# A two-layer attention block on one core: three PSUM banks for the row-maximum products and two for the scores, in place of two and three

## The chip, the core and the metric

The kernel runs on one core of a Trainium2 chip. The metric is the device time of one launch in microseconds (us), lower is better; the median of several runs is compared. The core has a tensor engine (PE, whose weight loads are listed apart as PEld), a vector engine (DVE), a scalar engine (ACT), GpSimd (POOL) and a sync engine (SP) that issues most DMAs. Each engine works through its own instruction list in order; semaphores tie the lists together. Matmul results land in PSUM, which has eight banks of 128 x 512 float32; one product of this kernel fills one bank.

## The reference

Two layers on x of shape 4 x 512 x 256. Layer 0 is linear attention (8 heads): softmaxes of q over features and of k over tokens, k'v, then q times that. Layer 1, which the change touches, is ordinary attention with 16 heads of 16 features. Both end in the same block: layer norm, modulation by a conditioning vector, silu, output projection, residual.

```
xn = layer_norm(x, norm_w, norm_b)
q, k = xn @ q_w + q_b, xn @ k_w + k_b                  # (B, T, 16 heads, 16)
att = softmax(einsum('bnhl,bmhl->bnmh', q, k) + (1 - mask) * -1e6, axis=2)
v = (xn @ v_w + v_b) * mask
y = einsum('bnmh,bmhl->bnhl', att, v)
x = x + silu(layer_norm(y) * (1 + scale) + shift) @ out_w + out_b
```

## The kernel before

Layer 0 goes first, batch by batch. Layer 1 is a pipeline of five turns: `turn(pre, att_b, post)` prepares batch `pre` (norm, q, k, v), does the attention of batch `att_b` and finishes batch `post` (norm, output projection). Turn 0 prepares batch 0 while layer 0 ends; turns 1 to 4 do the attention of batches 0 to 3, and turn 4 has nothing left to prepare. Every turn is written out by hand as 16 steps `s`, and each step as four slots `hh` (or `n`); every engine has its own list in that order.

A step of the attention computes, for a group `g` of four heads and a block `m` of 128 keys, four score products (line 1325, called S0 to S3 below, one for each `hh`), keys on the partitions and all 512 queries along the free axis. ACT takes the exponential of each (line 662) into `probs`; PE multiplies them by v one step later (`weigh`, line 1341, called W: four products of the step before, eight matmul rows in the trace). The exponential needs the row maximum of each query first. For that the products of queries by keys are computed a second time, queries on the partitions (line 1296, `maximum`, called M0 to M3, one for each block of queries), and DVE reduces each over its 512 keys (line 976). These maxima run six steps ahead of the scores, into the next batch. The maxima of a group of heads are turned by PE (`turn_max`), copied by ACT (`take_max_row`, line 670) and sent by DMA into two rows of `q_stack`.

On PE a step is S0 M0, S1 M1, W, S2 M2, S3 M3; behind slots 0 and 2 stands the `side` work of the step (transposes, projections), behind M1 and W in steps 2, 6, 10 and 14 `turn_max`, and in steps 5, 9 and 13 `turn_o`. Steps 13 to 15 have no side work. In the last turn the maxima stop after step 9 and the side work after slot 0 of step 11; from there on a step is S0, S1, W, S2, S3 alone (with one `turn_o`, in step 13).

The banks before: `SCORES = 0` (0 to 2), `MAXIMA = 3` (3 and 4), `OUTPUT = 5`, `TURNED = 6`, `SIDE = 7`. A score product waits until the exponential of the one three before it is done, a maximum product until the reduction of the one two before it is done. A batch has 64 of each, numbered `u` and `i` from 0 for each batch. Since 64 is not a multiple of 3, score 0 of a batch takes the bank of score 63 of the batch before.

In turn 0 there are no scores; `keep_warm` issues one product of zeros (line 1100) behind each maximum, into bank 2, which waits for nothing.

Of the kernel before, what the change touches and what calls it, by code (L numbers as in the profile page):

```python
# [10 lines left out]
P = 128  # L11
# [5 lines left out]
G, HG = 4, 4  # L17
# [6 lines left out]
K_MAX = R_MAX  # L24
K_EXP = R_MAX + 2
PROBS = 2
# [6 lines left out]
ALU = mybir.AluOpType  # L33
ACT = mybir.ActivationFunctionType
AX = mybir.AxisListType
# [25 lines left out]
def build(nc, a, out):  # L61
    with ExitStack() as ctx:
        def sb(name, shape, dt=F32):
            return ctx.enter_context(nc.sbuf_tensor(name, shape, dt))
# [4 lines left out]
        def counted(name, per_batch):  # L69
            return Signal(sem(name), per_batch)  # L70
# [13 lines left out]
        probs = sb("probs", [P, PROBS, HG, T])  # L84
# [47 lines left out]
        q_stack = sb("q_stack", [P, H1, T], BF16)  # L132
        k_stack = sb("k_stack", [P, H1, T], BF16)
        v_sum = sb("v_sum", [P, NT, D])
        v1 = sb("v1", [P, NT, H1, 32])
        row_max = sb("row_max", [P, G, NT, HG])
# [23 lines left out]
        ps = ctx.enter_context(nc.psum_tensor("ps", [P, 8, 512], F32))  # L160
# [2 lines left out]
        mask1_scratch = nc.dram_tensor("mask1_scratch", (B, 3, T), BF16, kind="Internal").ap()  # L163

        SCORES = 0
        MAXIMA = 3
        OUTPUT = 5
        TURNED = 6
        SIDE = 7
# [54 lines left out]
        a_read = counted("a_read", G * HG * NT)  # L224
# [5 lines left out]
        probs_ready = counted("probs_ready", G * NT * HG)  # L230
# [15 lines left out]
        STEPS = G * NT  # L246
# [23 lines left out]
        def first(b):  # L270
            return isinstance(b, int) and b == 0
# [15 lines left out]
        def maxima_at(pre, att_b, s):  # L287


            if att_b is None:  # L290
                if FIRST_MAXIMA <= s < FIRST_MAXIMA + HG + 2:
                    return (pre, *divmod(s - FIRST_MAXIMA, HG))
                return (None, 0, 0)
            g, m = divmod(s + 2 + NT, HG)
            if g < G:
                return (att_b, g, m)
            return (pre, g - G, m)
# [5 lines left out]
        def rows_turned_at(pre, att_b, s):  # L303

            if att_b is None:
                return (pre if s == FIRST_MAXIMA + HG else None, 0)
            if s % NT != 2:
                return (None, 0)
            return (att_b, s // NT + 1) if s // NT + 1 < G else (pre, 0)
# [227 lines left out]
        def _(act):  # L537
# [116 lines left out]
            def exponential(b, s, hh):  # L654
                u = HG * s + hh
                act.wait_ge(s_ps.sem, s_ps.at(b, u + 1))

                if s >= PROBS:
                    act.wait_ge(probs_used.sem, probs_used.at(b, s - PROBS + 1))
                elif not first(b):  # L660
                    act.wait_ge(probs_used.sem, probs_used.at(b - 1, STEPS + s - PROBS + 1))
                nc.scalar.activation(probs[:, s % PROBS, hh, :], ps[:, SCORES + u % 3, :], ACT.Exp  # L662
                                     ).then_inc(probs_ready.sem, 1)

            def take_max_row(b, g):
# [79 lines left out]
        def _(dve):  # L745
# [226 lines left out]
            def maximum(b, g, m, n):  # L972

                i = (g * HG + m) * NT + n
                dve.wait_ge(a_ps.sem, a_ps.at(b, i + 1))
                nc.vector.tensor_reduce(row_max[:, g, n, m:m + 1], ps[:, MAXIMA + i % 2, :], AX.X, ALU.max  # L976
                                        ).then_inc(a_read.sem, 1)

            def split_max(b, g):
# [114 lines left out]
        def _(pe):  # L1094
            mm = nc.tensor.matmul
            def keep_warm(count, bank):


                for _ in range(count):
                    mm(ps[:, bank, :], zeros[:, 0:P], zeros[:, :], start=True, stop=True)  # L1100
# [182 lines left out]
                    b_project(B - 1, OUTPUT)  # L1283


            def maximum(b, g, m, n):

                h = g * HG + m
                if m == 0 and n == 0:
                    pe.wait_ge(stack_loaded[g].sem, stack_loaded[g].at(b, 3 * 16))  # L1290
                i = h * NT + n
                if i >= 2:
                    pe.wait_ge(a_read.sem, a_read.at(b, i - 1))
                elif not first(b):
                    pe.wait_ge(a_read.sem, a_read.at(b - 1, STEPS * HG + i - 1))
                mm(ps[:, MAXIMA + i % 2, :], q_stack[0:K_MAX, h, n * P:(n + 1) * P], k_stack[0:K_MAX, h, :],  # L1296
                   start=True, stop=True).then_inc(a_ps.sem, 1)

            def turn_max(b, g):
# [13 lines left out]
            def scores(b, s, hh):  # L1313

                g, m = divmod(s, NT)
                if m == 0 and hh == 0:
                    pe.wait_ge(max_loaded[g].sem, max_loaded[g].at(b, 32))
                u = HG * s + hh
                if u >= 3:
                    pe.wait_ge(probs_ready.sem, probs_ready.at(b, u - 2))  # L1320
                elif not first(b):

                    last_in_bank = max(v for v in range(STEPS * HG) if v % 3 == u)
                    pe.wait_ge(probs_ready.sem, probs_ready.at(b - 1, last_in_bank + 1))
                mm(ps[:, SCORES + u % 3, :], k_stack[0:K_EXP, g * HG + hh, m * P:(m + 1) * P], q_stack[0:K_EXP, g * HG + hh, :],  # L1325
                   start=True, stop=True).then_inc(s_ps.sem, 1)

            def weigh(b, s):

                g, m = divmod(s, NT)  # L1330
                if g == 0:
                    pe.wait_ge(v1_ready.sem, v1_ready.at(b, m + 1))
                if m == 0:

                    if g >= 1:
                        pe.wait_ge(o_copied.sem, o_copied.at(b, g))
                    elif not first(b):
                        pe.wait_ge(o_copied.sem, o_copied.at(b - 1, G))
                for hh in range(HG):
                    pe.wait_ge(probs_ready.sem, probs_ready.at(b, HG * s + hh + 1))  # L1340
                    last = mm(ps[32 * hh:32 * hh + 32, OUTPUT, :], v1[:, m, g * HG + hh, :], probs[:, s % PROBS, hh, :],  # L1341
                              start=(m == 0), stop=(m == NT - 1))
                last.then_inc(probs_used.sem, 1)

            def turn_o(b, g):
                pe.wait_ge(o_copied.sem, o_copied.at(b, g + 1))

                if g < G - 1:
                    pe.wait_ge(max_row_ready.sem, max_row_ready.at(b, g + 2))
                elif isinstance(b, int) and b == B - 1:  # L1350
                    pe.wait_ge(y1_done.sem, y1_done.at(b, G - 1))
                else:
                    pe.wait_ge(max_row_ready.sem, max_row_ready.at(b + 1, 1))
                for n in range(NT):
                    last = nc.tensor.transpose(ps[:, TURNED, n * P:(n + 1) * P], o_sb[:, g % 2, n * P:(n + 1) * P], ident)  # L1355
                last.then_inc(o_tp_ps.sem, 1)
# [54 lines left out]
            def turn(pre, att_b, post, beside=lambda s: None):  # L1411
                for s in range(STEPS):
                    beside(s)
                    b, g, m = maxima_at(pre, att_b, s)
                    for hh in range(HG):
                        if att_b is not None:
                            scores(att_b, s, hh)
                        if b is not None:
                            maximum(b, g, m, hh)
                            if att_b is None:  # L1420
                                keep_warm(1, 2)
                            elif first(att_b) and s < 2:

                                keep_warm(1, TURNED)
                        if hh == 0:
                            side(pre, post, s - 1, 1)
                            if att_b is not None and s in (5, 9, 13):
                                turn_o(att_b, s // NT - 1)
                            if post is not None and s == 1:
                                turn_o(post, G - 1)  # L1430
                        if hh == 1:

                            if att_b is not None and s >= 1:
                                weigh(att_b, s - 1)
                            if post is not None and s == 0:
                                weigh(post, STEPS - 1)
                        if hh == 1:
                            row_b, row_g = rows_turned_at(pre, att_b, s)
                            if row_b is not None:
                                turn_max(row_b, row_g)  # L1440
                        if hh == 2:
                            side(pre, post, s, 0)

            def last_post():
# [12 lines left out]
                for j in range(2):  # L1457
# [3 lines left out]
                    last.then_inc(tail["out"], 1)  # L1461

            layer1(pe, turn, last_b, last_post)


# [39 lines left out]
```

## Time and profile before

| | |
|---|---|
| median of 3 runs | 437.83 us (436.17 to 438.0) |
| the profiled execution: its own time | 438.88 us |
| its span, first to last instruction | 437.1 us |
| mean granted TensorE clock | 0.972 |
| busy: PE, DVE, ACT, POOL | 91%, 74%, 56%, 21% |

The span leaves 1.8 us of the profiled execution's time outside. The first scores of turns 1 to 4 start at 158.62, 224.17, 294.02 and 365.57 us of the span; turn 0 lies before them. A busy share is an average over all of it; what a bank is worth is read from the waits of single instructions.

### The profile page before, as it was taken

The page shows a single profiled execution, that of the slowest core. Times are in us where ns is not written, and L with a number is a line of the kernel's source. Part 1 is how long each engine was busy: PE and PEld are TensorE (multiplying, and loading weights), DVE is VectorE, ACT ScalarE, POOL GpSimd, SP SyncE. Part 2 cuts the span into 40 slices and gives each one's busy share as a digit, 9 for nine tenths or more (in the row PEclk, how much of TensorE's full clock was granted, in tenths as well). Part 3 has the DMA queues.
Part 4 walks back from the last instruction along what each step waited for, and adds up shares of the span by engine and source line. Part 5 has one row for each costly group of instructions (what it writes and reads, how often), then busy time and mean ns, then how long its engine had stood idle before and what let it go on. Part 6 is the DMA issues. An engine that isn't in the chain of part 4 may idle for free.

```text
span 437.1 us, 6482 instructions
## 1 busy us (share of the span) xinstructions
PE 396.9 (91%) x1937; PEld 181.7 (42%) x1937; DVE 322.1 (74%) x694; ACT 245.8 (56%) x431; POOL 89.6 (21%) x82
## 2 busy tenths in 40 slices
PE   5797989988968899999988999988999998989996
PEld 1347465754635323333423334522343542233334
DVE  4567979888376797767889877779787786898123
ACT  1143342615723046777576786666688657767742
POOL 7913113040333000143000341101115300100000
PEclk9598999999996999999999999998999999999999
DMA  8930000000346220236320137611024642000101
GB/s 221 373 108 2 24 0 11 13 1 1 119 135 182 73 75 1 71 118 206 120 74 2 47 101 218 195 34 41 1 73 147 203 134 75 1 2 1 50 0 48
DMA packets 25929, 36.08 MB, mean 83 GB/s; under 512 B 2153, under 2 KB 21033, under 8 KB 25905
## 3 DMA queue, kind: packets, MB, share of 16 engines
q1 hardware_dynamic: 24944, 34.87, 25.5%
q10 hardware_dynamic: 960, 0.92, 0.7%
q8 instruction: 12, 0.20, 0.2%
q14 instruction: 13, 0.10, 0.1%
HBM read 20.96 MB, written 14.69 MB: 82 GB/s over the span
## 4 chain that ended last, share of the span: by engine, by line
PE 65%; DVE 19%; ACT 6%; issue 6%; POOL 3%; DMA 1%; ACTq 0%; DVEq 0%; SPq 0%; POOLq 0%
PE ps L1341 13%; PE ps L1158 12%; PE ps L1325 10%; PE ps L1296 10%; DVE row_max L976 7%; PE ps L1144 5%; DVE xn_in L806 3%; PE ps L1129 3%; PE ps L1152 3%; DVE stats L783 2%; PE ps L1204 2%; ACT probs L662 2%; PE ps L1355 1%; DVE xn_mid L806 1%; POOL rstd L470 1%
## 5 line engine op out<-in xcount | busy, mean ns | idle before, releaser
L976 DVE TENSOR_REDUCE row_max<-ps 128x1 f32<-128x512 f32 x256 | 167.4, 684 | 45.8 <-PE ps L1296 45.1
L662 ACT ACTIVATE probs<-ps 128x512 f32<-128x512 f32 x256 | 142.0, 594 | 62.8 <-PE ps L1325 62.1
L1296 PE MATMUL ps<-k_stack,q_stack 99*128 99x512 bf16 x256 | 98.9, 386 | 7.5 <-DVE row_max L976 5.6
L1325 PE MATMUL ps<-q_stack,k_stack 101*128 101x512 bf16 x256 | 96.5, 383 | 5.0 <-ACT probs L662 5.0
L1341 PE MATMUL ps<-probs,v 128*32 128x512 f32 x512 | 70.9, 612 | 0.0
L1325 PEld LDWEIGHTS ps<-q_stack,k_stack 101*128 101x128 bf16 x256 | 24.5, 97 | 66.2 <-ACT probs L662 35.3
L1296 PEld LDWEIGHTS ps<-k_stack,q_stack 99*128 99x128 bf16 x256 | 25.1, 98 | 55.8 <-DVE row_max L976 38.2
L468 POOL TENSOR_TENSOR var_eps<-mean_var,eps_col 128x4 f32<-128x4 f32 x15 | 3.0, 199 | 185.8 <-DVE mean_var L790 185.8
L1158 PE MATMUL ps<-w_out,tanh_h 128*128 128x256 f32 x128 | 30.6, 380 | 0.2
L1158 PE MATMUL ps<-w_qv,xn_t 128*128 128x512 f32 x64 | 29.0, 594 | 0.0
L482 POOL TENSOR_TENSOR qk_rest<-qk,qk_part 128x1024 f32<-128x1024 f32 x8 | 17.1, 2136 | 57.5 <-ACT qk_part L577 57.5
L1100 PE MATMUL ps<-zeros 128*128 128x512 bf16 x81 | 27.7, 439 | 1.2 <-DVE zeros L753 1.2
L1158 PEld LDWEIGHTS ps<-w_out,tanh_h 128*128 128x128 f32 x128 | 24.1, 190 | 6.7 <-DVE tanh_h L816 1.8
L485 POOL TENSOR_TENSOR qk_part<-qk_rest,qk_part 128x1024 bf16<-128x1024 f32 x8 | 17.0, 2128 | 41.0 <-ACT qk_part L581 41.0
L552 ACT ACTIVATE xn_t<-ps,cols 128x512 f32<-128x512 f32 x16 | 12.0, 770 | 21.6 <-PE ps L1129 20.9
L588 ACT ACTIVATE probs<-probs,k_negmax 128x512 f32<-128x512 f32 x8 | 5.8, 722 | 26.4 <-DVE k_negmax L849 26.4
L1341 PEld LDWEIGHTS ps<-probs,v 128*32 128x32 f32 x512 | 11.2, 108 | 22.7 <-issue 19.1
L569 ACT ACTIVATE qk<-ps,cols 128x512 f32<-128x512 f32 x16 | 11.0, 687 | 16.8 <-PE ps L1144 16.8
L476 POOL TENSOR_TENSOR x<-x,vec 128x1024 f32<-128x1024 f32 (+1 forms) x8 | 18.9, 2362 | 0.0
L1129 PE MATMUL ps<-consts,xn_in 128*128 128x128 f32 x40 | 9.7, 329 | 10.1 <-DVE xn_in L806 10.1
L670 ACT COPY max_row<-ps 8x512 bf16<-8x512 bf16 x16 | 8.9, 558 | 17.2 <-PE ps L1309 17.2
L806 DVE TENSOR_SCALAR xn_in<-x,mean_var,rstd 128x256 f32<-128x256 f32 (+1 forms) x32 | 16.6, 566 | 2.5 <-POOL rstd L470 2.5
(113 smaller groups left out, 507.6 us busy)
## 6 DMA issues: line engine op xcount, KB each, us to landing
scratch<-qk_part SPq DMA_DIRECT2D x16, 384.0 KB, 2.9
q_stack<-scratch SPq DMA_DIRECT2D x16, 384.0 KB
k_stack<-scratch SPq DMA_DIRECT2D x16, 384.0 KB
scratch<-qk_part SPq DMA_DIRECT2D x16, 256.0 KB, 2.5
scratch<-qk_part SPq DMA_DIRECT2D x16, 128.0 KB, 1.8
x<-in_x SPq DMA_DIRECT2D x1, 1536.0 KB, 13.0
out<-x SPq DMA_DIRECT2D x3, 512.0 KB, 3.6
mask_wide<-in_mask_BxSx_fk SPq DMA_DIRECT2D x4, 256.0 KB, 3.1
```

Source lines behind the costliest of these rows:

```text
L476: nc.gpsimd.tensor_tensor(tokens_of(b), tokens_of(b), bias_out[:, layer:layer + 1, :].to_broadcast([P, NT, D]), ALU.add).then_inc(plus_rea ...
L482: nc.gpsimd.tensor_tensor(qk_rest[:, f, :, :], qk[:, f, :, :], qk_part[:, 0, f, :, :], ALU.subtract).then_inc(rest_ready.sem, 1)
L662: nc.scalar.activation(probs[:, s % PROBS, hh, :], ps[:, SCORES + u % 3, :], ACT.Exp).then_inc(probs_ready.sem, 1)
L806: nc.vector.tensor_scalar(xn[m][:, n, :], src[:, n, :], mean_var[m][:, n, 0:1], rstd[m][:, n:n + 1], ALU.subtract, ALU.mult).then_inc(xn_r ...
L976: nc.vector.tensor_reduce(row_max[:, g, n, m:m + 1], ps[:, MAXIMA + i % 2, :], AX.X, ALU.max).then_inc(a_read.sem, 1)
L1100: mm(ps[:, bank, :], zeros[:, 0:P], zeros[:, :], start=True, stop=True)
L1129: last = nc.tensor.transpose(ps[:, bank, n * P:(n + 1) * P], xn[i % 2][:, n, f * P:(f + 1) * P], ident)
L1144: last = mm(ps[:, bank, :], wt[:, half, o * P:(o + 1) * P], xn_t[1][:, half, :], start=(half == 0), stop=(half == KT - 1))
L1158: last = mm(out_cols, left[:, f, n * P:(n + 1) * P], wt[:, f, 0:width], start=(f == 0), stop=(f == KT - 1))
L1296: mm(ps[:, MAXIMA + i % 2, :], q_stack[0:K_MAX, h, n * P:(n + 1) * P], k_stack[0:K_MAX, h, :], start=True, stop=True).then_inc(a_ps.sem, 1)
L1325: mm(ps[:, SCORES + u % 3, :], k_stack[0:K_EXP, g * HG + hh, m * P:(m + 1) * P], q_stack[0:K_EXP, g * HG + hh, :], start=True, stop=True). ...
L1341: last = mm(ps[32 * hh:32 * hh + 32, OUTPUT, :], v1[:, m, g * HG + hh, :], probs[:, s % PROBS, hh, :], start=(m == 0), stop=(m == NT - 1))
```

## The change

Banks 0 and 1 are the scores', banks 2, 3 and 4 the maxima's. A score product now waits for the exponential of the one two before it, and a maximum product for the reduction of the one three before it. Since 64 is a multiple of 2 and not of 3, the batch boundary moves too: score 0 now waits for the exponential of score 62 instead of 63, and maximum 0 for the reduction of maximum 63 instead of 62. The maxima of a new batch begin at step 10 of a turn.

Bank 2 is no longer free in turn 0, so the product of zeros goes into the bank of the maximum that follows it, ahead of that maximum and behind its wait.

```diff
-        MAXIMA = 3
+        MAXIMA = 2
...
-                nc.scalar.activation(probs[:, s % PROBS, hh, :], ps[:, SCORES + u % 3, :], ACT.Exp
+                nc.scalar.activation(probs[:, s % PROBS, hh, :], ps[:, SCORES + u % 2, :], ACT.Exp
...
-                nc.vector.tensor_reduce(row_max[:, g, n, m:m + 1], ps[:, MAXIMA + i % 2, :], AX.X, ALU.max
+                nc.vector.tensor_reduce(row_max[:, g, n, m:m + 1], ps[:, MAXIMA + i % 3, :], AX.X, ALU.max
...
-            def maximum(b, g, m, n):
+            def maximum(b, g, m, n, warm=False):
...
-                if i >= 2:
-                    pe.wait_ge(a_read.sem, a_read.at(b, i - 1))
+                if i >= 3:
+                    pe.wait_ge(a_read.sem, a_read.at(b, i - 2))
                 elif not first(b):
-                    pe.wait_ge(a_read.sem, a_read.at(b - 1, STEPS * HG + i - 1))
-                mm(ps[:, MAXIMA + i % 2, :], q_stack[0:K_MAX, h, n * P:(n + 1) * P], k_stack[0:K_MAX, h, :],
+                    last_in_bank = max(v for v in range(STEPS * HG) if v % 3 == i)
+                    pe.wait_ge(a_read.sem, a_read.at(b - 1, last_in_bank + 1))
+                if warm:
+                    keep_warm(1, MAXIMA + i % 3)
+                mm(ps[:, MAXIMA + i % 3, :], q_stack[0:K_MAX, h, n * P:(n + 1) * P], k_stack[0:K_MAX, h, :],
...
-                if u >= 3:
-                    pe.wait_ge(probs_ready.sem, probs_ready.at(b, u - 2))
+                if u >= 2:
+                    pe.wait_ge(probs_ready.sem, probs_ready.at(b, u - 1))
                 elif not first(b):
 
-                    last_in_bank = max(v for v in range(STEPS * HG) if v % 3 == u)
+                    last_in_bank = max(v for v in range(STEPS * HG) if v % 2 == u)
...
-                            maximum(b, g, m, hh)
-                            if att_b is None:
-                                keep_warm(1, 2)
-                            elif first(att_b) and s < 2:
+                            maximum(b, g, m, hh, warm=att_b is None)
+                            if att_b is not None and first(att_b) and s < 2:
```

On PE, at step 5 of turn 0 and at the projection of layer 0 behind it (line 1158, `w_out`), the rows move as follows; 1296 (1299 after the change) is a maximum, 1100 a product of zeros, `a_read` the count of reductions done:

```order
-L1296 MATMUL ps<-k_stack,q_stack 128x512 [waits a_read]
-L1100 MATMUL ps<-zeros 128x512
-L1296 MATMUL ps<-k_stack,q_stack 128x512 [waits a_read]
-L1100 MATMUL ps<-zeros 128x512
-L1296 MATMUL ps<-k_stack,q_stack 128x512 [waits a_read]
-L1100 MATMUL ps<-zeros 128x512
+L1100 MATMUL ps<-zeros 128x512 [waits a_read]
+L1299 MATMUL ps<-k_stack,q_stack 128x512
+L1100 MATMUL ps<-zeros 128x512 [waits a_read]
+L1299 MATMUL ps<-k_stack,q_stack 128x512
+L1100 MATMUL ps<-zeros 128x512 [waits a_read]
+L1299 MATMUL ps<-k_stack,q_stack 128x512
 L1158 MATMUL ps<-w_out,tanh_h 128x256 [waits silu_ready0]
```

Each product of zeros has moved from behind its maximum to ahead of it and has taken over its wait. Elsewhere, in turns 1 to 4, no row moves on any engine; only what the waits count is another.

## Rows read from the trace of the kernel before

**Rows 1.** The page: the chain that ended last, share of the span by engine.
```profile
PE 65%; DVE 19%; ACT 6%; issue 6%; POOL 3%; DMA 1%; ACTq 0%; DVEq 0%; SPq 0%; POOLq 0%
```

**Rows 2.** Groups by line: busy us, mean ns of one, idle before and its releaser.
```profile
L976 DVE TENSOR_REDUCE row_max<-ps 128x1 f32<-128x512 f32 x256 | 167.4, 684 | 45.8 <-PE ps L1296 45.1
L662 ACT ACTIVATE probs<-ps 128x512 f32<-128x512 f32 x256 | 142.0, 594 | 62.8 <-PE ps L1325 62.1
...
L670 ACT COPY max_row<-ps 8x512 bf16<-8x512 bf16 x16 | 8.9, 558 | 17.2 <-PE ps L1309 17.2
```

**Rows 3.** Waits: engine, line, releaser, us in total, times, longest.
```profile
PEld ps L1296 <- DVE row_max L976: 38.2, 77, 1.6
PEld ps L1325 <- ACT probs L662: 35.3, 46, 1.4
```

**Rows 4.** Timeline (start, us), from W of step 13 to step 14, turn 2.
```profile
285.15 0.39 PE L1325 MATMUL ps<-q_stack,k_stack 101*128 101x512 bf16 x1
...
286.04 0.38 PE L1325 MATMUL ps<-q_stack,k_stack 101*128 101x512 bf16 x1
286.55 0.39 PE L1296 MATMUL ps<-k_stack,q_stack 99*128 99x512 bf16 x1
...
287.14 0.39 PE L1296 MATMUL ps<-k_stack,q_stack 99*128 99x512 bf16 x1
...
285.58 2.21 ACT L662 ACTIVATE probs<-ps 128x512 f32<-128x512 f32 x4 [0.94 <-PE ps L1325]
...
285.80 1.29 DVE L976 TENSOR_REDUCE row_max<-ps 128x1 f32<-128x512 f32 x2 [0.22 <-PE ps L1296]
```

**Rows 5.** Timeline of one step of the last turn without maxima.
```profile
414.06 0.82 PE L1325 MATMUL ps<-q_stack,k_stack 101*128 101x512 bf16 x3
414.48 2.06 ACT L662 ACTIVATE probs<-ps 128x512 f32<-128x512 f32 x4 [0.48 <-PE ps L1325]
...
415.13 0.39 PE L1325 MATMUL ps<-q_stack,k_stack 101*128 101x512 bf16 x1 [0.26 <-ACT probs L662]
...
415.45 1.21 PE L1341 MATMUL ps<-probs,v 128*32 128x512 f32 x8
```

**Rows 6.** Timeline, step 14 of turn 2 to the start of turn 3.
```profile
290.28 0.38 PE L1325 MATMUL ps<-q_stack,k_stack 101*128 101x512 bf16 x1
290.46 1.52 ACT L662 ACTIVATE probs<-ps 128x512 f32<-128x512 f32 x3
...
294.02 0.39 PE L1325 MATMUL ps<-q_stack,k_stack 101*128 101x512 bf16 x1 [0.92 <-ACT probs L662]
```

**Rows 7.** Timeline, turn 0, steps 5 and 6.
```profile
144.34 0.39 PE L1296 MATMUL ps<-k_stack,q_stack 99*128 99x512 bf16 x1 [0.66 <-DVE row_max L976]
...
144.78 3.61 PE L1158 MATMUL ps<-w_out,tanh_h 128*128 128x256 f32 x16
...
142.33 0.68 DVE L976 TENSOR_REDUCE row_max<-ps 128x1 f32<-128x512 f32 x1
...
149.04 4.86 DVE L976 TENSOR_REDUCE row_max<-ps 128x1 f32<-128x512 f32 x8
```

**Rows 8.** Timeline, turn 2: reduction of M3 of step 9, M0 of step 10.
```profile
268.15 0.69 DVE L976 TENSOR_REDUCE row_max<-ps 128x1 f32<-128x512 f32 x1 [0.61 <-PE ps L1296]
268.17 0.38 PE L1296 MATMUL ps<-k_stack,q_stack 99*128 99x512 bf16 x1
```

**Rows 9.** Timeline, waits of PE in turns 2 and 4.
```profile
257.91 0.38 PE L1325 MATMUL ps<-q_stack,k_stack 101*128 101x512 bf16 x1 [0.50 <-ACT probs L662]
...
263.15 0.39 PE L1296 MATMUL ps<-k_stack,q_stack 99*128 99x512 bf16 x1 [0.30 <-DVE row_max L976]
...
383.56 0.39 PE L1296 MATMUL ps<-k_stack,q_stack 99*128 99x512 bf16 x1 [1.10 <-DVE row_max L976]
```

**Rows 10.** Windows of turns 2 and 3: length, PE PEld DVE ACT POOL busy (x), PEclk, DMA share, GB/s.
```profile
225.20:295.00 69.80, 66.16 (x354) 27.31 (x354) 57.28 (x119) 49.98 (x90) 13.42 (x10) 1.00 0.32 100
295.00:366.50 71.50, 67.77 (x353) 27.53 (x352) 57.09 (x119) 50.17 (x91) 13.42 (x10) 0.98 0.32 97
```

More of the change, by code:

```diff
@@ L1318, in scores @@
                 u = HG * s + hh
-                if u >= 3:
-                    pe.wait_ge(probs_ready.sem, probs_ready.at(b, u - 2))
+                if u >= 2:
+                    pe.wait_ge(probs_ready.sem, probs_ready.at(b, u - 1))
                 elif not first(b):
-                    last_in_bank = max(v for v in range(STEPS * HG) if v % 3 == u)
+                    last_in_bank = max(v for v in range(STEPS * HG) if v % 2 == u)
                     pe.wait_ge(probs_ready.sem, probs_ready.at(b - 1, last_in_bank + 1))
-                mm(ps[:, SCORES + u % 3, :], k_stack[0:K_EXP, g * HG + hh, m * P:(m + 1) * P], q_stack[0:K_EXP, g * HG + hh, :],
+                mm(ps[:, SCORES + u % 2, :], k_stack[0:K_EXP, g * HG + hh, m * P:(m + 1) * P], q_stack[0:K_EXP, g * HG + hh, :],
                    start=True, stop=True).then_inc(s_ps.sem, 1)
```

## The prediction

> **What bounds the kernel now.** I read first the chain that ended last: 65% of it is PE and 19% DVE [rows 1], so time comes out where PE stands idle. PE idles at products that wait for a free bank. The groups by line say what frees one: a reduction takes 684 ns alone, an exponential 594 ns, and both engines sit idle before them for 45 and 63 us in all [rows 2]. The waits say how often: the weight load of a maximum waited for DVE 77 times, 38.2 us, that of a score for ACT 46 times, 35.3 us [rows 3]. A weight load waits early, under the product before it, so these sums are more than PE lost; but they show that both rings bind, about equally. A bank is taken from one and given to the other.
>
> Then I read single steps on the timeline. In a step without side work, counted from S2 at 285.15, the products would follow each other by 0.22 us. S0 of the next step stands at 0.89, but M0 only at 1.40 and M1 at 1.99: each 0.05 behind the end of a reduction, since the two reductions run from 0.65 to 1.35 and to 1.94 [rows 4]. So DVE holds PE here, with 0.29 us before M0 and 0.15 before M1, and ACT does not: its first exponential starts at 0.43. In the last steps of the last turn, without maxima, S1 waits 0.26 us for the first exponential of its step although it has three banks [rows 5].
>
> **Delays used below.** All from [rows 4, 5]: product start to exponential 0.42, exponential 0.60 (in a row 0.55, from 2.21 for four), its end to the waiting product 0.05; the same for a reduction with 0.70 and 0.60. So with two banks a score needs 0.42 + 0.60 + 0.05 = 1.07 us after the score two before it, and 0.54 more for the one behind.
>
> **1. The last steps of the last turn, no maxima: a loss.** Before: S2, S3, S0 at 0, 0.22, 0.44, S1 at 1.07, W at 1.39 [rows 5]. After: S2 0, S3 0.22, S0 must wait for the exponential of S2, 1.07; S1 for that of S3, which ACT starts at 0.97 and ends at 1.56, so 1.61; W at 1.93. That is +0.53 us, in each of the four steps whose W is 12 to 15. Nothing hides it, since DVE has no work there. In one of them ACT first copies `o_sb`; I allow 0.17 more for it, an estimate between nothing (PE's `turn_o` covers it) and 0.5: 4 x 0.53 + 0.17 = **+2.3 us**.
>
> **2. Steps with maxima and no side work: nearly even.** M0 and M1 lose their waits. But S0 now waits until 1.07 and S1 until 1.61, and M1 stands at 1.83 in place of 1.99 [rows 4]: only -0.17. The maxima's ring wins 0.44, the scores' ring takes back 0.27. Where ACT copies `max_row` (558 ns, [rows 2]) between S2's and S3's exponential, S3's ends near 2.0 and S1 is late at 2.04: +0.25 (step 2 to 3 of turns 1 to 3, 6 to 7 of turn 1, 10 to 11 of turn 1, 2 to 3 of turn 4).
>
> **3. The batch boundary of the maxima: a new wait.** At step 10 of turns 1 to 3 M0 takes bank 0, which M3 of step 9 has just filled. In turn 2 that reduction runs from 268.15 to 268.84 and M0 stood at 268.17 [rows 8]; it will stand at 268.89: +0.72 us, and nothing later in steps 10 to 13 has slack, since side products fill PE. It is so in turns 2 and 3. In turn 1 step 10 is without side work; there M0 goes from 1.40 to 1.99 by [rows 4], and W is +0.43 late.
>
> **4. The batch boundary of the scores: a wait moved.** S0 of a turn waited 0.92 us for the exponential of the last score before it [rows 6]; now it waits for the last but one. But in step 14 ACT has the `max_row` copy and a v copy before S3's exponential, which starts at 290.46 [rows 6] and ends at 291.06; S1 of step 15, at 290.28 before, must now stand behind it at 291.1, +0.83. Carried through steps 14, 15 and 0 the two come to about +0.14 for each of the three boundaries.
>
> **5. Steps 5 to 9 of turns 2 and 3.** Here ACT and DVE do the long operations of the norm and of the splitting. PE waited 0.30 us (0.46 of delay) for DVE at 263.15 and 0.50 (0.65 of delay) for ACT at 257.91 [rows 9]. The first goes, and I allow as much for a like one in step 5, a little less because DVE is behind there: -0.8. The second gets worse: S0 hung on the exponential that ended at 257.86, the first behind a tanh and a cast; with two banks S3, which stood three slots ahead, hangs on it and S0 on the next one, 0.4 later. Steps 6 and 7 have such a lateness of 0.2 once. Together about -0.2 for a turn.
>
> **6. Turn 0 and the product of zeros: a gain.** In step 5 M2 and M3 waited for DVE; M3 stood at 144.34, the projection of layer 0 behind it at 144.78 [rows 7]. With three banks the fourth product there waits for the reduction that starts at 142.33 and ends at 143.01, not for the one behind it. Zeros ahead of the maximum delay the chain by one product, 0.22, in which DVE waits: 142.33 + 0.22 + 0.68 + 0.05 = 143.28, zeros and M3 0.44, projection at 143.72: -1.05 us. What follows is DVE without a break (8 reductions in 4.86 us, [rows 7]), so all of it moves forward, and the first norm of turn 1 with it. If the zeros cost DVE one product more, or the DMA of the first maxima lands late, -0.5 is left; if the zeros are hidden, -1.27.
>
> **7. Steps 0 to 2 of turns 1 to 3, and the head of turn 4.** In the former PE waits for DVE's statistics, POOL and the normalised tiles; nothing is won or lost. In turn 4 the 1.10 us wait of M3 at 383.56 [rows 9] is for a reduction stuck behind a norm; a third bank takes 0.9 of it at W5, but DVE then sets the pace, and behind the tanh on ACT the scores give it back: about -0.1 at step 9.
>
> **The sum.** Turn 0 -1.05. Turn 1: copies 3 x 0.25 less 0.06, boundary 0.43, free steps -0.25, scores' boundary 0.14: +1.0. Turns 2 and 3: 0.19 - 0.2 + 0.72 - 0.17 + 0.14 = +0.7 each. Turn 4: -0.1 + 2.3 = +2.2. In all **+3.55 us**. Made against the profiled execution: 438.88 + 3.55 = 442.4. That execution lay 1.05 above the median, so I forecast the median at 437.83 + 3.55 = **441.4 us**.
>
> **Rivals.**
> *Faster: DVE's waits were the bound.* If ACT starts its exponentials early enough that S1 does not wait, the free and DVE-held steps give their full 0.44, in some 12 steps of turns 1 to 4, 5.3 us; with 1.05 of turn 0 against the 2.3 of the tail and 1.9 of the maxima's boundary: -2.2, 435.6 us. For it speaks that ACT is the less loaded engine (142 against 167 us in these lines, [rows 2]); against it that it is latency, 1.07 for two banks, that S0 meets and not load. It decides at S1: before 1.61 in a free step it would be right. Chance 0.10.
> *No change.* The middle of the kernel hides more than I think (the losses of 2 to 5 lie under the norm's wait at steps 0 to 2, as part of them must): -1.05 + 2.3 + a third of 2.4 = +2.0 or less, 439.8 us at most. Chance 0.22.
> *Slower through the clock.* Turn 3 took 71.50 us against 69.80 of turn 2 with the same work, and its granted clock was 0.98 against 1.00 [rows 10]: a short fall to the lower level costs 1.7 us. The tail has the longest new idle time of PE. If the clock falls there once, 443 us, within my range; if it stays down for the four steps, each is bound by PE at twice 1.9 + 0.3, about 4.2 in place of 3.07, another +4.5: 446 us, chance 0.04.
>
> The Trainium skill, TensorE: Matmul & The Clock Gate, "A second HAM failure mode: psum-queue depth-cycling", reports a kernel with bf16 products of 512 columns whose cycling through PSUM banks, with small idle times of PE between, made the clock go back and forth. The trace does not bear it out for the rings before: turn 2, with both rings waiting, shows 1.00 [rows 10]; by that rule every turn would cost like turn 3 at least, some 1.7 us each, by the rows none need.
>
> **How the numbers follow.** My own case has 0.64, the rivals 0.36. Bounds of my case: the middle from 0 (all hidden) to +4 (each copy and cast at its full length), the tail 2.1 to 2.8, turn 0 from -1.27 to -0.5; 438.7 to 444.1. With the rivals at both ends the range is 437.6 to 444.6. Half a per cent, 2.2 us, is about what a measurement of this kernel tells from no change: above 440.0 lie most of my case and the clock, 0.67; within 0.23; below 435.6 0.10.
>
> **What would show it.** Last turn: W to W 3.07 in place of 2.54, with S0 and S1 each waiting for ACT. Step 10 of turns 2 and 3: M0 waiting 0.7 for DVE, the largest wait of a maximum left outside the norms. Free steps: no wait of M0 and M1, S0 at 1.07 and S1 at 1.61 from S2, W 0.17 earlier. In the waits, the score's weight load on ACT grows well over 35 us and the maximum's on DVE falls under 25. Turn 0: projection near 143.7. I am wrong if free steps win their 0.44, if the tail's step stays at 2.5, or if the clock moves.

## The result

The changed kernel took 439.22 us in the median of 20 runs (436.82 to 443.33), the kernel before 437.47 in 20 runs beside them (434.75 to 441.75). The ratio is 1.006, 95% interval 1.0032 to 1.0088: slower by 2.6 us, 1.4 to 3.8 (the two medians alone differ by 1.75). The forecast was 441.4 in 437.6 to 444.6, that is +3.55 us or 0.8%. The median of 439.22 lies in that range, but below the 440.0 above which the forecast saw most of its chance, and the rival "no change" allowed up to 439.8: the time alone does not tell the two apart. The steps below do.

The profiled execution alone would have misled. It took 436.99 us, 1.9 less than that of before, at a granted clock of 0.988 in place of 0.972. Sorted by granted clock the runs tell the two apart; for the kernel before these are the runs beside the experiments below, on three chips. At 0.987 and 0.988 they show, before, 434.53 to 434.76 (3 runs) and, after, 436.82 to 437.34 (6 runs), 2.4 us more in the median; at 0.98, before 435.49 to 437.93 (12 runs), after 438.74 to 439.8 (5 runs). So the traces are compared piece by piece, where both show a clock of 1.00.

The page after: the groups of the two rings (line, engine, names, count, busy us, mean ns, idle before and its releaser).

```profile
span 435.2 us, 6480 instructions
...
PE 63%; DVE 17%; ACT 9%; issue 6%; POOL 3%; DMA 1%; ACTq 0%; DVEq 0%; SPq 0%; POOLq 0%
...
L1328 PE MATMUL ps<-q_stack,k_stack 101*128 101x512 bf16 x256 | 97.4, 384 | 10.0 <-ACT probs L662 8.2
L1299 PE MATMUL ps<-k_stack,q_stack 99*128 99x512 bf16 x256 | 97.7, 381 | 2.8 <-DVE row_max L976 2.8
...
L1328 PEld LDWEIGHTS ps<-q_stack,k_stack 101*128 101x128 bf16 x256 | 24.4, 97 | 90.9 <-ACT probs L662 64.1
...
L1299 PEld LDWEIGHTS ps<-k_stack,q_stack 99*128 99x128 bf16 x256 | 25.1, 98 | 20.3 <-issue 6.2
```

The waits of the weight loads (engine, output and line, releaser: us in all, count, longest us), answering to [rows 3]:

```profile
PEld ps L1328 <- ACT probs L662: 64.1, 100, 1.5
...
PEld ps L1299 <- DVE row_max L976: 5.2, 8, 1.1
```

The chain moved from DVE (19% in [rows 1], now 17%) to ACT (6%, now 9%). The weight load of a score waited 64.1 us for ACT in place of 35.3, that of a maximum 5.2 us for DVE in place of 38.2. The ring that got a bank all but stopped waiting and the one that gave it waits more. A weight load waits under the product before it, so PE itself lost far less. Before the change its groups read:

```profile
L1296 PE MATMUL ps<-k_stack,q_stack 99*128 99x512 bf16 x256 | 98.9, 386 | 7.5 <-DVE row_max L976 5.6
L1325 PE MATMUL ps<-q_stack,k_stack 101*128 101x512 bf16 x256 | 96.5, 383 | 5.0 <-ACT probs L662 5.0
```

PE stood idle 10.0 us before scores in place of 5.0, and 2.8 before maxima in place of 7.5.

The table of steps says where. Each number is the time from the first product of one W to that of the next, taken from the timeline of PE: the first is W1 to W2 of a turn (W n stands in step n and belongs to step n-1). The last of a row is W0 to W1 of the next turn. In the rows of turn 4 the last is W15 to the W behind it.

```
before
turn 1  5.06 3.57 4.57 5.00 3.31 3.51 4.56 5.01 3.31 3.51 4.57 5.02 3.30 3.52 4.02 3.64
turn 2  5.26 3.57 4.57 5.38 3.37 3.57 5.22 5.48 4.57 4.78 4.58 5.01 3.31 3.51 4.02 3.65
turn 3  5.80 4.64 4.57 5.39 3.36 3.58 5.21 5.48 4.58 4.78 4.58 5.01 3.31 3.51 4.10 3.58
turn 4  3.31 3.51 3.64 5.14 3.47 3.57 3.41 3.59 4.14 3.90 2.40 2.71 2.54 2.55 1.68
after
turn 1  5.98 3.76 4.56 5.00 3.23 3.76 4.57 5.00 3.83 3.76 4.57 5.02 3.10 4.16 3.50 3.65
turn 2  5.25 3.76 4.57 5.00 3.57 3.76 5.52 5.00 5.32 4.78 4.57 5.02 3.10 4.16 3.49 3.65
turn 3  5.26 3.76 4.57 5.00 3.37 3.76 5.51 5.01 5.31 4.78 4.58 5.01 3.10 4.16 3.50 3.60
turn 4  3.10 3.88 3.13 4.73 3.66 3.79 3.79 3.68 4.14 3.91 2.88 3.25 2.88 2.89 1.53
```

A step of one kernel has the same length in turns 2 and 3 to 0.02 us nearly everywhere; before, W15 to W0 and W0 to W1 differ by 0.08 and 0.07; after, W5 to W6 by 0.20 and W0 to W1 by 0.05. 5.80 and 4.64 of before, turn 3, are another matter, a fall of the clock that belongs to that execution. The first number of turn 1, 5.98 in place of 5.06, is counted with turn 0: W1 comes earlier, and PE then waits 1.36 us in place of 0.44 for the tiles that DVE normalises, so W2 gains less than W1.

A free step after the change, from the timeline of PE, ACT and DVE in turn 2, step 13 to 14; S2 stands at 282.85. It answers to [rows 4].

```profile
283.93 0.39 PE L1328 MATMUL ps<-q_stack,k_stack 101*128 101x512 bf16 x1
284.16 0.38 PE L1299 MATMUL ps<-k_stack,q_stack 99*128 99x512 bf16 x1
284.42 0.39 PE L1328 MATMUL ps<-q_stack,k_stack 101*128 101x512 bf16 x1
284.65 0.38 PE L1299 MATMUL ps<-k_stack,q_stack 99*128 99x512 bf16 x1
...
283.28 2.24 ACT L662 ACTIVATE probs<-ps 128x512 f32<-128x512 f32 x4 [0.94 <-PE ps L1328]
...
283.50 1.29 DVE L976 TENSOR_REDUCE row_max<-ps 128x1 f32<-128x512 f32 x2 [0.22 <-PE ps L1299]
```

S0 stands at 1.08 from S2 and S1 at 1.57: each waits for an exponential. The maxima follow 0.23 behind, with no wait. The step is 3.10 in place of 3.31.

### The profile page after: what moved, and what is told of

It reads as the page before. It is cut to its first block, busy times and chain, and to the rows that moved or that the text cites. A ratio compares the mean times of both kernels' runs of the same rounds, so it can differ in the third digit from the quotient of the medians.

```text
span 435.2 us, 6480 instructions
## 1 busy us (share of the span) xinstructions
PE 391.8 (90%) x1937; PEld 177.8 (41%) x1937; DVE 321.7 (74%) x694; ACT 247.9 (57%) x431; POOL 89.6 (21%) x82
## 4 chain that ended last, share of the span: by engine, by line
PE 63%; DVE 17%; ACT 9%; issue 6%; POOL 3%; DMA 1%; ACTq 0%; DVEq 0%; SPq 0%; POOLq 0%
PE ps L1344 13%; PE ps L1158 12%; PE ps L1328 11%; PE ps L1299 8%; DVE row_max L976 6%; PE ps L1144 5%; ACT probs L662 3%; DVE xn_in L806 3%; PE ps L1129 3%; PE ps L1152 2%; DVE stats L783 2%; PE ps L1204 2%; POOL rstd L470 1%; DVE xn_mid L806 1%; PE ps L1358 1%
## 5 line engine op out<-in xcount | busy, mean ns | idle before, releaser
L662 ACT ACTIVATE probs<-ps 128x512 f32<-128x512 f32 x256 | 144.3, 594 | 64.1 <-PE ps L1328 63.1
L1299 PE MATMUL ps<-k_stack,q_stack 99*128 99x512 bf16 x256 | 97.7, 381 | 2.8 <-DVE row_max L976 2.8
L1344 PE MATMUL ps<-probs,v 128*32 128x512 f32 x512 | 69.2, 605 | 0.0
L1328 PEld LDWEIGHTS ps<-q_stack,k_stack 101*128 101x128 bf16 x256 | 24.4, 97 | 90.9 <-ACT probs L662 64.1
L1100 PE MATMUL ps<-zeros 128*128 128x512 bf16 x81 | 26.6, 423 | 1.8 <-DVE zeros L753 1.2
L1344 PEld LDWEIGHTS ps<-probs,v 128*32 128x32 f32 x512 | 10.3, 108 | 26.3 <-issue 16.5
L1158 PEld LDWEIGHTS ps<-w_qv,xn_t 128*128 128x128 f32 x64 | 11.8, 190 | 14.2 <-issue 14.2
```

The source lines that it names most:

```text
L1158: last = mm(out_cols, left[:, f, n * P:(n + 1) * P], wt[:, f, 0:width], start=(f == 0), stop=(f == KT - 1))
L1299: mm(ps[:, MAXIMA + i % 3, :], q_stack[0:K_MAX, h, n * P:(n + 1) * P], k_stack[0:K_MAX, h, :], start=True, stop=True).then_inc(a_ps.sem, 1)
L1328: mm(ps[:, SCORES + u % 2, :], k_stack[0:K_EXP, g * HG + hh, m * P:(m + 1) * P], q_stack[0:K_EXP, g * HG + hh, :], start=True, stop=True). ...
```

## The experiments

Nine kernels ran, one of them twice; all times are medians with the ratio to the kernel before on the same chip, and a difference in us is that ratio's. The step lengths are read as above, each from one trace.

**The third maxima bank taken away again.**

```diff
-                nc.vector.tensor_reduce(row_max[:, g, n, m:m + 1], ps[:, MAXIMA + i % 3, :], AX.X, ALU.max
+                nc.vector.tensor_reduce(row_max[:, g, n, m:m + 1], ps[:, MAXIMA + i % 2, :], AX.X, ALU.max
...
-                if i >= 3:
-                    pe.wait_ge(a_read.sem, a_read.at(b, i - 2))
+                if i >= 2:
+                    pe.wait_ge(a_read.sem, a_read.at(b, i - 1))
...
-                mm(ps[:, MAXIMA + i % 3, :], q_stack[0:K_MAX, h, n * P:(n + 1) * P], k_stack[0:K_MAX, h, :],
+                mm(ps[:, MAXIMA + i % 2, :], q_stack[0:K_MAX, h, n * P:(n + 1) * P], k_stack[0:K_MAX, h, :],
```

> The change with the third maxima bank taken away again: two score banks, two maxima banks, one bank unused. My account: the scores' loss stands alone. Last turn from step 11 on as slow as with the change (about 2.8 us a step against 2.5 before). Free steps (13 to 15) lose both ways: W to W 3.4 or more in place of 3.31. Step 10 of turns 2 and 3 back to no wait at M0, since 64 is a multiple of 2. In turn 0 the projection of layer 0 again near its old distance from step 5. Time: slower than the kernel before by 4 to 6 us. Rival, that the third maxima bank is worth nothing: the same time as the changed kernel, within 1 us.

440.89 us, ratio 1.0091 (1.007 to 1.0112), +4.0, at the low end of what I expected. With two and two, a free step takes 3.31, as before: the loss that I expected there (3.4) did not come, since S0 and M0 then wait at about the same time. M0 of step 10 is at its old place (W9 to W10 4.57, and 3.32 in turn 1). The steps with a copy (3.76), W14 to W15 (4.15) and the tail (2.89, 3.25, 2.88, 2.88) are those of the changed kernel. So these losses are the scores' alone, and 5.32 and 3.83 are the maxima's boundary. The rival, that the third maxima bank is worth nothing, falls by the steps: a free step takes 3.31 in place of 3.10, W4 to W5 5.39 in place of 5.00. The times say the same less sharply: +4.0 against +2.6 by the ratios, whose intervals overlap, and at clock 0.988 439.99 (one run) against 437.1.

**The product of zeros ahead of the maximum, alone.**

```diff
+                if warm:
+                    keep_warm(1, MAXIMA + i % 2)
...
-                            maximum(b, g, m, hh)
-                            if att_b is None:
-                                keep_warm(1, 2)
-                            elif first(att_b) and s < 2:
+                            maximum(b, g, m, hh, warm=att_b is None)
+                            if att_b is not None and first(att_b) and s < 2:
```

> The kernel before with one part of the change alone: in turn 0 the product of zeros goes into the maximum's own bank, ahead of it and behind its wait. My account: zeros ahead delay each chain of the 2-bank ring in turn 0 by one product, 0.2 us at full clock, so the kernel is 0 to 1 us slower than the kernel before; the turns 1 to 4 are as before. Rival, that the faster start of the changed kernel comes from where the zeros stand: turn 0 some 2 us shorter.

437.45 us, ratio 1.0036 (1.0013 to 1.0058): +1.6, a little more than the 0 to 1 that I expected. Turns 1 to 4 are those of before to 0.02 us, apart from one fall of the clock. The cost lies in turn 0: from the projection of layer 0 to W2 of turn 1 24.7 us in place of 23.6. With two banks, each pair of maxima there takes 1.40 us in place of 1.20: a maximum that starts 0.22 later behind its wait leaves DVE idle in each round. This kernel and the changed one have the same clock in turn 0 (0.90, 0.67 and 0.68, then 1.00), so their difference is the third bank's: from the first maximum to W2 of turn 1 33.1 against 30.7, **-2.4 us**.

**Five banks for the last scores.**

```diff
+        RING = 2
+        TAIL_FROM = 44
+
+        def score_bank(b, u):
+            if isinstance(b, int) and b == B - 1 and u >= TAIL_FROM:
+                return (u - TAIL_FROM + TAIL_FROM % RING) % 5
+            return u % RING
...
+                if u >= TAIL_FROM and isinstance(b, int) and b == B - 1:
+                    before = [v for v in range(u) if score_bank(b, v) == score_bank(b, u)]
+                    if score_bank(b, u) >= RING:
+                        pe.wait_ge(a_read.sem, a_read.at(b, STEPS * HG))
...
```

> The changed kernel, but in the last turn the scores from step 11 on turn through five banks, the three of the maxima (done by then) with them. My account: the tail's loss is latency of a two-bank ring; step to step falls from 2.8 to 2.3 or less, where ACT's four exponentials (2.2 us) become the bound, so W12 to the end is 2 to 3 us shorter than in the changed kernel and 1 shorter than before. Rival, that ACT's rate sets the tail already: under 0.5 us.

437.87 us, ratio 1.0032 (1.0004 to 1.006). W11 to the last W takes 1.96, 3.13, 2.13, 2.54, 2.11, together 11.87 us; the changed kernel 13.43, the kernel before, with three banks, 11.88. So the loss in the tail is the ring's, 1.56 us, and it comes back; but I expected 2 to 3 us, which would have made the tail 1 us shorter than before. The timeline of PE and ACT in the last steps shows why it is not:

```profile
416.44 1.04 PE L1341 MATMUL ps<-q_stack,k_stack 101*128 101x512 bf16 x4
417.41 1.64 PE L1357 MATMUL ps<-probs,v 128*32 128x512 f32 x8
418.98 1.04 PE L1341 MATMUL ps<-q_stack,k_stack 101*128 101x512 bf16 x4
...
416.87 2.06 ACT L669 ACTIVATE probs<-ps 128x512 f32<-128x512 f32 x4 [0.48 <-PE ps L1341]
419.41 2.06 ACT L669 ACTIVATE probs<-ps 128x512 f32<-128x512 f32 x4 [0.48 <-PE ps L1341]
```

All four scores now go out at once, and W behind them lasts 1.57 us (417.41 to 418.98) in place of 1.00, because it waits for the exponentials it multiplies. The next scores stand behind W in PE's list, so ACT works 2.06 and idles 0.48: 2.54, the period of before. From three banks up the tail is bound by that order, not by banks.

**The maxima's banks in another order.**

```diff
+        maxima_banks = []
+        while len(maxima_banks) < 64:
+            maxima_banks += [0, 1] if len(maxima_banks) in (6, 8) else [0, 1, 2]
...
```

> The changed kernel with another order of the maxima's banks: two pairs 0 1, 0 1 in place of triples at maxima 6 to 9 (steps 11 and 12, under side products), so that the last maximum of a batch does not sit in the bank of the first of the next. My account: the step W9 to W10 falls back to 4.6 in turns 2 and 3 and from 3.8 to 3.3 in turn 1; 1.9 us in all. Rival, that other waits lie under it: less than 0.7 us comes back.

437.35 us, ratio 1.0021 (0.9996 to 1.0046). W9 to W10 is 4.58 in turns 2 and 3 (from 5.32 and 5.31) and 3.23 in turn 1 (from 3.83), together 2.07 us; but for one fall of the clock in turn 2 no other step changed. Nothing lay under that wait.

**ACT's copies behind the exponential of slot 3.**

```diff
-                        if hh == 2 and row_b is not None:
+                        if hh == 3 and row_b is not None:
...
-                        if hh == 2 and pre is not None and s >= STEPS - 2:
+                        if hh == 3 and pre is not None and s >= STEPS - 2:
```

> The changed kernel, with ACT's copy of max_row and the v copies of steps 14 and 15 moved from between the exponentials of slots 2 and 3 to behind that of slot 3. My account: with two score banks S1 of the next step waits for slot 3's exponential, so each copy between costs 0.45 us against a free step. The six steps of 3.76 without other limits fall to 3.3, W14 to W15 from 4.16 to 3.4: with steps 2 to 3, 6 to 7, 10 to 11 and the boundary some 3 to 4 us in all. Rival, that ACT's load and not the place of the copy counts: the copies reappear one slot later, under 1 us.

437.08 us, ratio 0.9982 (0.995 to 1.0014). Where the clock stays at 1.00, the steps of 3.76 fall to 3.31 (turn 1) and 3.49 (turns 2 and 3), in turn 4 3.88 to 3.43 and 3.79 to 3.51, and W14 to W15 falls from 4.16 to 3.31. But W7 to W8, where ACT has tanh and a cast as well, rises from 5.52 to 5.97 in turns 2 and 3 and from 3.79 to 4.24 in turn 4, and W15 to W0 in turn 2 from 3.49 to 4.05. In all about 4.0 us by the steps and 3.4 by the ratios, as expected, but only net of the 0.45 given back in each of turns 2 to 4, in the way that the rival named.

> The kernel before with the same move of ACT's copies, as a control. My account: with three score banks nobody waits for slot 3's exponential one slot later, so the steps of 3.51 stay; only the batch boundary, where score 0 waited for the last exponential behind a v copy, gains 0.4 us in each of three turns: -1.2 us. Rival: the copies cost as much here as with two banks, and all steps with a copy gain 0.4.

The same edit in the kernel before: 437.39 us, ratio 1.0012 (0.998 to 1.0043). The expected -1.2 us did not come. Its copy steps stay at 3.51 and 3.57, and the batch boundary falls from 4.02, 4.02 and 4.10 to 3.54, 3.81 and 3.62; but W7 to W8 rises by 0.18 in each of turns 2 to 4 and the tail by 0.25, which I had not foreseen, so that a net -0.4 is left in the steps. With three score banks the place of the copy hardly matters; with two it is worth 0.27 to 0.46 us a step.

**The remedies together.**

> The changed kernel with both former remedies: five banks for the scores of the last turn from step 11 on, and the order of the maxima's banks without the clash at the batch boundary. My account: the parts add, -1.55 and -2.0 us: 3.6 less than the changed kernel, some 0.9 less than before. Rival, that one gain hides under the other: 2 us or less.

Five banks and the maxima's order: 435.46 us, ratio 0.9963 (0.9934 to 0.9992). Tail 11.87 and boundary 3.22, 4.57, 4.58 both stand: the gains add. That is 1.6 us under the kernel before, for 0.9 expected.

> Both remedies and the late copies together. My account: 6 us or more less than the changed kernel, 3 to 4 us less than before (1% faster). Rival: DVE, at 2.4 us for four reductions in a row plus its norms, sets the pace and 2 us of it are lost.

With the late copies too: 433.21 us, ratio 0.9899 (0.9858 to 0.994), faster than both kernels: 4.4 us under the kernel before by the ratio, for 3 to 4 expected.

> The kernel with the three remedies once more, beside the one with zeros on the same chip: 3 to 4 us less than the kernel before if the first measurement holds; equal to it within 1 us if that one drew only good clocks.

Once more: 430.5 us, ratio 0.9891 (0.9859 to 0.9922), 4.8 us under the kernel before. It holds.

> The kernel with the three remedies (five banks for the last scores, the maxima's banks in another order, the copies late) and four products of zeros into the side bank at step 1 of turns 1 to 3, in the time in which PE waits for the normalised tiles. Theory: part of the scatter between runs is the clock falling after that wait; the stretch W1 to W3 then takes 10.4 to 10.6 us in place of 9.0 (5.25 + 3.76). Filled, no run shows a fall there and the scatter of the times is smaller; median 1 to 2 us under the kernel without it. Rival: the zeros, 0.9 us of products in a wait of 1.2, only delay the scores, or the fall comes elsewhere: same time or up to 2 us slower.

```diff
                             pe.wait_ge(v_sum_ready.sem, v_sum_ready.at(pre - 1, 2))
+                            keep_warm(4, SIDE)
```

430.63 us, ratio 0.9883 (0.9857 to 0.9908): no difference from the kernel without the zeros beside it, where 1 to 2 us were expected. Its six runs span 429.55 to 432.63, those without 430.4 to 434.33, at clocks of 0.976 to 0.988 and 0.972 to 0.988. The one trace with the zeros has no fall in turns 1 to 4, the one without them beside it has one in turn 1; six runs don't tell whether the zeros prevent it. In turns 2 and 3 W1 to W2 is 5.26 with and without, so they cost nothing there.

## Why the prediction was right, point by point

The direction, the place and most of the terms held. Term by term, by the table:

| step of the prediction | forecast | measured |
|---|---|---|
| 6, turn 0 | -1.05 | -1.05 (-1.25 at equal clock) |
| turn 1 (W2 to W2 of turn 2) | +1.0 | +1.0 |
| turn 2 (W2 to W0) | +0.7 | +0.69 |
| turn 3 (the same, clock's fall left out) | +0.7 | +0.39 |
| 7, turn 4 to W11 | -0.1 | +0.13 |
| 1, tail | +2.3 | +1.55 |
| sum | +3.55 | +2.7 (+2.5) |

The sum of the table, 2.5 to 2.7, agrees with the measured 2.6 (1.4 to 3.8). So the mechanism was right and the size too large by 0.9, most of it in the tail (0.75) and in turn 3 (0.31). The range of 437.6 to 444.6 does not hold the rivals' own 435.6 and 446, which it was said to include.

**1, the tail: the mechanism right, the size too large.** The step forecast at 3.07 in place of 2.54 is 2.88. The timeline of the changed kernel, answering to [rows 5]:

```profile
411.48 0.60 PE L1328 MATMUL ps<-q_stack,k_stack 101*128 101x512 bf16 x2
411.90 2.16 ACT L662 ACTIVATE probs<-ps 128x512 f32<-128x512 f32 x4 [0.72 <-PE ps L1328]
...
412.56 0.88 PE L1328 MATMUL ps<-q_stack,k_stack 101*128 101x512 bf16 x2 [0.47 <-ACT probs L662]
...
413.36 1.07 PE L1344 MATMUL ps<-probs,v 128*32 128x512 f32 x8
414.36 0.60 PE L1328 MATMUL ps<-q_stack,k_stack 101*128 101x512 bf16 x2
```

S0 waits until 1.08 from S2 and W starts at 1.88; forecast were 1.07 and 1.93. But W then holds PE for 1.00 (413.36 to 414.36), where before it held it for 1.15: in [rows 5] W started so early that its last products waited for an exponential. I charged the later start in full and did not see that W absorbed 0.15 of it. For the same reason the last W came 0.15 earlier behind W15. The step with the copy of `o_sb` lost 0.54 (3.25 for 2.71), the two behind it 0.34 each, so the 0.17 allowed for the copy was about right (0.20); the step ahead of it lost 0.48.

**2, free steps and copies: right.** Free steps -0.21 (forecast -0.17), copy steps +0.25 and, from step 2 to 3 of turns 1 to 3, +0.19; only step 2 to 3 of turn 4 lost more, 0.37. The control with the copies late shows that it is the place of the copy.

**3, the maxima's boundary: right.** The change's M3 and M0 in steps 9 and 10 of turn 2 (timeline of PE and DVE), answering to [rows 8]:

```profile
264.70 0.38 PE L1299 MATMUL ps<-k_stack,q_stack 99*128 99x512 bf16 x1
264.92 0.38 PE L1328 MATMUL ps<-q_stack,k_stack 101*128 101x512 bf16 x1
265.87 0.39 PE L1299 MATMUL ps<-k_stack,q_stack 99*128 99x512 bf16 x1 [0.57 <-DVE row_max L976]
...
265.12 0.69 DVE L976 TENSOR_REDUCE row_max<-ps 128x1 f32<-128x512 f32 x1 [0.61 <-PE ps L1299]
```

M0 stands 0.95 behind S0 in place of 0.22: +0.73, forecast +0.72, and 0.52 in turn 1 for 0.43. With the other bank order it is gone.

**4, the scores' boundary: right.** W14 to W0 was 7.53 and is 7.66 in turns 1 and 2: +0.13, forecast +0.14; in turn 3 it was 7.61 and is 7.66. The timeline of PE and ACT shows the wait where it was put, answering to [rows 6]:

```profile
287.24 0.39 PE L1328 MATMUL ps<-q_stack,k_stack 101*128 101x512 bf16 x1
...
288.58 0.39 PE L1328 MATMUL ps<-q_stack,k_stack 101*128 101x512 bf16 x1 [0.73 <-ACT probs L662]
...
287.95 1.65 ACT L662 ACTIVATE probs<-ps 128x512 f32<-128x512 f32 x3
```

**5, steps 5 to 9: right in sum.** W4 to W5 -0.38, W5 to W6 +0.20 in turn 2 and nothing in turn 3, W6 to W7 +0.19, W7 to W8 +0.30, W8 to W9 -0.48: -0.17 in turn 2 and -0.37 in turn 3, forecast -0.2 for each. I gave turn 3 the numbers of turn 2. Step 5 to 6 differs between them after the change (3.57 and 3.37) by when ACT begins a cast (timeline of ACT, turn 2 and turn 3):

```profile
244.61 1.04 ACT L577 CAST qk_part<-qk 128x1024 bf16<-128x1024 f32 x1 [0.37 <-ACT qk L569]
...
314.94 1.04 ACT L577 CAST qk_part<-qk 128x1024 bf16<-128x1024 f32 x1 [0.17 <-ACT qk L569]
```

That is 0.29 and 0.09 behind W5. The exponential of S1 stands behind the cast, and S3, which with two banks waits for it, stands 1.89 and 1.69 behind W5. Before the change the cast began at the same 0.29 and 0.09, but with three banks the step was 3.37 in both turns. Why the cast begins later in turn 2 is not found.

**6, turn 0: the number right, the way to it incomplete.** Measured where both traces have clock 1.00: from the fourth maximum to the projection 4.68 before, 3.41 after, -1.27; the product of zeros that now stands ahead of the fourth maximum takes 0.22 of this back, which leaves -1.05. Behind the projection (to W2 of turn 1) it is 23.6 in both. A cleaner pair is the changed kernel and the control with late copies, whose turn 0 has the banks and the zeros of before (ACT's copies there may stand one slot later). Both traces show the same fall of the clock there (windows of the changed kernel, then of the control):

```profile
130.00:136.00 6.00, 4.60 (x17) 3.10 (x17) 3.31 (x6) 3.33 (x4) 1.19 (x1) 0.72 0.59 172
...
130.00:136.00 6.00, 4.58 (x17) 3.13 (x17) 3.28 (x5) 3.32 (x4) 1.21 (x1) 0.72 0.61 173
```

From the first product of the maxima's stretch (133.17 and 133.18) to W2 of turn 1 it is 31.10 and 32.35: -1.25. With the zeros ahead and two banks it is 33.53. So the zeros alone cost 1.2 and the third bank alone won 2.4, where I had 0.22 and 1.27; that the difference came out at -1.05 is in part luck. What I did not see is that the equality behind the projection is the third bank's work: the zeros ahead cost 1.1 there with two banks, and the third hides it. The profiles of before and after show a larger gain, W2 of turn 1 at 164.27 in place of 168.37 and the projection at 140.71, not near the 143.7 that I gave. Most of it is not the change's: in the trace of before the clock is 0.55 from 134.5 to 140.0 us, and layer 0 too was slower there.

**The rivals.** *Faster* needed S1 before 1.61 in a free step; it stands at 1.57, and the step wins 0.21, not 0.44. *No change* needed the losses hidden under the norm's wait at steps 0 to 2: they are not, each stands in the table, though a median of 439.22 is within the 439.8 that this rival allowed. *The clock* is real but not tied to the tail. One experiment, with the maxima's banks in the other order, shows the same stretch (W1 to W3) of turn 2 and turn 3 with and without a fall; windows, with PE, PEld, DVE, ACT and POOL busy (x), PEclk, DMA share, GB/s:

```profile
227.00:237.60 10.60, 9.18 (x45) 3.17 (x44) 8.34 (x24) 6.18 (x13) 1.22 (x2) 0.84 0.01 2
298.40:307.40 9.00, 7.58 (x46) 2.91 (x46) 8.32 (x24) 6.17 (x13) 1.22 (x2) 1.00 0.00 0
...
231.00:233.00 2.00, 1.44 (x8) 0.48 (x11) 1.90 (x8) 1.82 (x4) 0.00 (x0) 0.70 0.03 8
233.00:235.00 2.00, 2.00 (x13) 0.55 (x6) 0.84 (x2) 0.20 (x1) 0.00 (x0) 0.50 0.00 0
```

The same DVE and ACT work, 1.6 us longer, with the clock at half from some 232 to 235 us, behind the wait of PE for the normalised tiles. Such falls come and go: the two traces of the kernel with the three remedies have one in turn 1 and none, and the run with the fall took 434.23 us against 430.12 (the clock of layer 0 and turn 0 differs too). That they make most of the scatter between runs is argued from this; single runs show their mean clock alone. From W11 of the last turn to the last W the clock is 1.00 in all twelve traces. The Trainium skill (TensorE: Matmul & The Clock Gate, "A second HAM failure mode: psum-queue depth-cycling") reports a kernel whose clock went back and forth as its products cycled through PSUM banks. The trace does not show that here: turns 1 to 3 of the changed kernel ran with both rings turning and waiting at 1.00 throughout, turn 3 in 70.4 us. At equal mean clock the changed kernel was still 2.1 to 3.6 us slower (medians 437.1 against 434.7 at 0.988, 439.2 against 437.1 at 0.98, 441.4 against 437.7 at 0.977), so the mean clock does not explain the difference. Whether the change makes falls more frequent, these runs do not settle.

## What to carry to other kernels

A ring of banks is priced by latency: the time from a product to its consumer's start, the consumer, and the semaphore (here 0.42 + 0.60 + 0.05 us) against the products that PE can put between. Look for the places where nothing stands between, the tail above all, and for what sits between two reads in the consumer's list. When a ring's length does not divide the batch, look up who has the first bank of the next batch: here that wait cost 2.1 us, against a net loss of 2.6 for the whole change, and an order with two short rounds under other work removed it. Two and three banks paid once the tail had five banks, the maxima another order and the copies another place: 1% faster than the kernel before.

## What was not expected of the hardware

Starting the weighted products early does not always end them early. Counted from S2 in the last steps, W began at 1.88 with two banks and held PE for 1.00, at 1.39 with three and held it for 1.15, and at 0.97 with five and held it for 1.57: with three and with five banks it ended at 2.54, since it waits for the exponentials. And the mean granted clock of a run said more about its time than the change did: at 0.988 the changed kernel ran in 436.8 to 437.3 us, at 0.977 in 441.2 to 441.7.
